# The opening of a two-phase transformer block: who sums the first squares, and in which order the first block's side work runs

**Profile.** How to read it: one execution, slowest core, us unless ns; L and a number is a source line. 1 busy time by engine, 2 the same in 40 slices (tenths; PEclk the granted TensorE clock), 3 DMA queues, 4 the chain that set the end, 5 groups by cost and what they waited for, 6 DMA issues and landing times. The chain is left out here.

```text
span 1972.8 us, 25496 instructions
## 1 busy us (share of the span) xinstructions
PE 1876.5 (95%) x8382; PEld 829.6 (42%) x8382; DVE 1421.0 (72%) x1785; ACT 926.9 (47%) x1416; POOL 927.1 (47%) x645
## 2 busy tenths in 40 slices
PE   6789999999999999999999999999999999999796
PEld 2334444444444444444444444444444444443342
DVE  6989767868866876786786686654667766776865
ACT  5564335234424423523533431221676676676573
POOL 2756435224323523522432331311677878878674
PEclk9989999999999999999999999999999999999998
DMA  8320320211112112021111121213301011011011
GB/s 304 106 86 12 112 74 12 87 52 32 54 36 69 39 57 72 11 86 53 30 54 36 48 65 33 87 47 125 115 22 65 1 65 65 21 43 43 0 44 64
DMA packets 71158, 119.55 MB, mean 61 GB/s; under 512 B 5009, under 2 KB 32657, under 8 KB 69649
## 3 DMA queue, kind: packets, MB, share of 16 engines
q1 hardware_dynamic: 71056, 118.40, 18.0%
HBM read 80.11 MB, written 38.27 MB: 60 GB/s over the span
## 5 line engine op out<-in xcount | busy, mean ns | idle before, releaser
L718 PE MATMUL bank<-Y,wsw 128*128 128x512 f16 x3072 | 687.7, 380 | 19.9 <-ACT late L925 11.7
L1120 POOL TENSOR_TENSOR late<-late 128x512 f16<-128x512 f32 x128 | 183.6, 1434 | 621.7 <-ACT late L933 620.9
L718 PEld LDWEIGHTS bank<-Y,wsw 128*128 128x128 f16 x3072 | 298.5, 98 | 391.7 <-ACT late L925 15.1
L2104 DVE SCALAR_TENSOR_TENSOR f_A<-bank,gu_s,f_A 128x512 f32<-128x512 f32 x352 | 260.1, 743 | 171.8 <-ACT f_A L1923 158.7
L695 PE MATMUL bank<-late,wout 128*128 128x512 f16 x1536 | 352.6, 379 | 1.6 <-POOL late L1120 1.6
L1998 POOL TENSOR_TENSOR f_A<-f_A 128x512 f32<-128x512 f32 x176 | 260.3, 1479 | 127.9 <-DVE f_A L2104 127.7
L1923 ACT ACTIVATE f_A<-bank,gu_s 128x512 f32<-128x512 f32 x338 | 231.4, 686 | 159.6 <-PE bank L1855 142.1
L1814 PE MATMUL bank<-f_HH,f_down_hi 128*128 128x512 f16 x704 | 268.1, 382 | 10.4 <-POOL f_HH L2015 9.8
L645 PE MATMUL bank<-H,wqkv 128*128 128x512 f16 x1008 | 227.8, 384 | 10.4 <-ACT H L785 6.6
L695 PEld LDWEIGHTS bank<-late,wout 128*128 128x128 f16 x1536 | 150.1, 98 | 190.8 <-issue 15.5
L1188 DVE TENSOR_TENSOR late<-late,bank 128x512 f32<-128x512 f32 x128 | 87.4, 683 | 197.9 <-PE bank L718 192.1
(11 more groups left out here) (207 smaller groups left out, 2181.4 us busy)
## 6 DMA issues: line engine op xcount, KB each, us to landing
X<-xT SPq DMA_DIRECT2D x14, 1024.0 KB, 5.5
room<-packed SPq DMA_DIRECT2D x48, 176.0 KB, 2.4
h_scratch<-X SPq DMA_DIRECT2D x8, 1024.0 KB, 4.4
f_X<-x_scratch SPq DMA_DIRECT2D x8, 1024.0 KB, 5.6
x_scratch<-X SPq DMA_DIRECT2D x28, 256.0 KB, 2.7
h_scratch<-SQ SPq DMA_DIRECT2D x28, 256.0 KB, 2.6
outT<-f_X SPq DMA_DIRECT2D x7, 1024.0 KB, 4.2
room<-wswT SPq DMA_DIRECT2D x4, 1024.0 KB, 5.4
```

The lines of the kernel that those rows point to most:

```text
L718: mm = nc.tensor.matmul(out[:], wsw[:, pw, k, col:col + P], Y[:, px, k, :], start=(k == 0 and pw == 0 and px == 0), stop=(k == DT - 1 and ...
L1120: nc.gpsimd.tensor_tensor(UG[:, j % 2, 1, :], G, UG[:, j % 2, 0, :], ALU.subtract).then_inc(UG_low, 1)
L2104: nc.vector.scalar_tensor_tensor(a, EV[ev_bank(j, m, steps)][:], gu_s[:, which * I_T + j, g:g + 1], a, ALU.mult, ALU.add).then_inc(by_dve, 1)
```

**Starting point.**

| what | value |
|---|---|
| time, median of 3 runs (lowest to highest) | 1972.22 us (1971.51 to 1974.57) |
| the profiled execution's own time | 1974.62 us |
| its span | 1972.8 us |
| TensorE (PE) busy | 1876.5 us, 95% |
| VectorE (DVE) busy | 1421.0 us, 72% |
| ScalarE (ACT) busy | 926.9 us, 47% |
| GpSimd (POOL) busy | 927.1 us, 47% |
| PE busy in 0 to 140 us of the span | 101.57 us |
| PE busy in 140 to 300 us | 153.87 us of 160 |

**Reference program.**

```python
def _rms(x):
    return x * jax.lax.rsqrt(jnp.mean(x * x, axis=-1, keepdims=True) + EPS)
mod = (_silu(c) @ wmod).reshape(c.shape[0], 6, 1, -1)
sa, ca, ga, sb, cb, gb = (mod[:, i] for i in range(6))
h = _layernorm(x) * (1 + ca) + sa
q, k, v = jnp.split(_rms(h) @ w_qkv.T, 3, axis=-1)
w = jnp.exp(_rms(k))
y = jax.nn.sigmoid(_rms(q)) * (jnp.cumsum(w * v, axis=1) / (jnp.cumsum(w, axis=1) + 1e-06))
u, g = jnp.split(y @ w_swiglu.T, 2, axis=-1)
x = x + ga * (h + u * jax.nn.silu(g) @ w_out.T)
h = _layernorm(x) * (1 + cb) + sb
x = x + gb * ffn(h)
...
```

**Change tried.**

- GpSimd no longer adds the squares of k and q of block 0; `reduce_qk` on TensorE sums the four squared tiles and the epsilon tile by five f32 matmuls with the ones. The four squares get four buffers.
- Block 0's reciprocals of the k and q roots, and block 0's and 1's of the variance, lie in PSUM banks (`EARLY_DEV`); so do the row that modulation multiplies by (`C_BANK`) and the ones that the first scans read (`RUN_BANK`), which ScalarE copies there.
- The 1 that is added to `mod[:, CA]` is added by ScalarE, in place of VectorE.
- `modulation(1)` on VectorE moves from behind the inverse of the h root to the end of the early code.
- The low part of the V weights is made by VectorE in place of GpSimd. GpSimd makes those of `PU[1]`, `PG[1]` and `PU[2]` in the first iteration, in place of ahead of it; the high part of `PU[2]` moves there as well.
- On TensorE the early reductions of block 0's loop stand behind other groups (0, 3, 5, 9 in place of 1, 4, 6, 9), on ScalarE the split of the Q weights, a square root and some weight splits stand earlier, and two DMA issues of the first iteration change places.

```diff
@@ -156,14 +156,18 @@
                       (KSQ, 0): O_BANK[0], (KSQ, 1): R_BANK[QSQ]}
-        EARLY_DEV = {(VAR, 1): LATE[0], (HSQ, 0): LATE[2], (HSQ, 1): SQ2[:, 1, :]}
+        EARLY_DEV = {(VAR, 0): bank[2][:], (VAR, 1): O_BANK[1][:], (KSQ, 0): O_BANK[0][:], (QSQ, 0): R_BANK[QSQ][:],
+                     (HSQ, 0): LATE[2], (HSQ, 1): SQ2[:, 1, :]}
+        C_BANK, RUN_BANK = bank[6], bank[2]
         EH = [LATE[1], SQ2[:, 0, :]]
...
         RING = [SQ[0][:, 0, :], SQ[0][:, 1, :], SQ2[:, 0, :], SQ2[:, 1, :]]
-        QK_RING = {(KSQ, 0): [SQ[1][:, c % 2, :] for c in range(DT)], (QSQ, 0): [SQ[1][:, c % 2, :] for c in range(DT)],
+        FOUR = [SQ[1][:, 0, :], SQ[1][:, 1, :], LATE[3], HR[:]]
+        QK_RING = {(KSQ, 0): FOUR, (QSQ, 0): FOUR,
                    (QSQ, 1): LATE, (KSQ, 1): [SQ[f][:, i, :] for f in (1, 0) for i in range(2)]}
@@ -325,9 +330,9 @@
         LANDED = {PG[1]: PG[0], PO[1]: PO[0], PG[2]: PG[1], PO[2]: PU[2], PU[3]: PG[2], PG[3]: PO[2], PO[3]: PU[3]}
-        HIGHS = [PK, PV, PQ, PU[0], PG[0], PO[0], PU[1], PU[2], PG[1], PO[1], PG[2], PO[2], PU[3], PG[3], PO[3]]
-        POOL_LOWS = [PK, PV, PQ, PU[0], PG[0], PO[0], PU[1], PG[1], PU[2], PO[1], PG[2], PO[2], PU[3], PO[3]]
-        DVE_LOWS = [PG[3]]
+        HIGHS = [PK, PV, PQ, PU[0], PG[0], PO[0], PU[1], PG[1], PO[1], PU[2], PG[2], PO[2], PU[3], PG[3], PO[3]]
+        POOL_LOWS = [PK, PQ, PU[0], PG[0], PO[0], PU[1], PG[1], PO[1], PU[2], PG[2], PO[2], PU[3], PO[3]]
+        DVE_LOWS = [PV, PG[3]]
@@ -475,11 +480,11 @@
             def first_iteration():
+                load_x(2)
                 load_piece(PG[2])
-                load_x(2)
-                load_piece(PO[2])
                 load_h(0, 0)
                 load_h(0, 1)
+                load_piece(PO[2])
                 load_piece(PU[3])
@@ -595,7 +600,10 @@
                 elif kind == HSQ:
-                    pe.wait_ge(root[0], b + 1 if early(b) else 2 * b + 1)
+                    if early(b):
+                        pe.wait_ge(scaled, DT * (b + 1))
+                    else:
+                        pe.wait_ge(root[0], 2 * b + 1)
                 elif isinstance(b, int) and b == 0 or kind == MEAN and early(b):
@@ -604,6 +612,8 @@
                     pe.wait_ge(root[FAMILY[kind]], 2 * b)
+                    if kind == QSQ and early(b):
+                        pe.wait_ge(q_norm, DT)
                     if kind == MEAN and not (isinstance(b, int) and b <= 2):
@@ -633,6 +643,21 @@
+            def reduce_qk(kind):
+                for c in range(DT + 1):
+                    if c < DT:
+                        pe.wait_ge(squared[1], DT * nth_squares(kind, 0) + c + 1)
+                    else:
+                        pe.wait_ge(eh_ready, 1)
+                    if c == 0:
+                        bank_read(kind, 0)
+                    mm = nc.tensor.matmul(sum_bank(kind, 0)[:], ones[:], QK_RING[kind, 0][c] if c < DT else EH[0],
+                                          start=c == 0, stop=c == DT)
+                    if c in (1, 2):
+                        mm.then_inc(sq_sum[1], c)
+                mm.then_inc(reduced[1], 1)
@@ -654,12 +679,14 @@
                     qkv_group(b, n, QKV_BANK[n % 4])
-                    if b == 0 and n in (1, 4):
-                        reduce_tiles({1: VAR, 4: HSQ}[n], n == 1)
-                    if b == 0 and n in (6, 9):
-                        reduce(*{6: (KSQ, 0), 9: (HSQ, 1)}[n])
+                    if b == 0 and n in (0, 3):
+                        reduce_tiles({0: VAR, 3: HSQ}[n], n == 0)
+                    if b == 0 and n == 5:
+                        reduce_qk(KSQ)
+                    if b == 0 and n == 9:
+                        reduce(HSQ, 1)
                     if b == 1 and n == 0:
-                        reduce(QSQ, 0)
+                        reduce_qk(QSQ)
                     if b == 1 and n == 2 * DT - 1:
@@ -789,15 +816,10 @@
                 act.wait_ge(qkv_out, QKV * b + n + 1)
-                if (kind, b) == (QSQ, 1):
-                    act.wait_ge(eh_added, 2)
-                elif (kind, b) == (KSQ, 1):
+                if (kind, b) == (KSQ, 1):
                     act.wait_ge(sq_sum[0], 3 * (nth_squares(HSQ, 1) + 1))
-                    act.wait_ge(sq_sum[1], 6)
-                elif c >= 2:
-                    act.wait_ge(sq_sum[1], 3 * use + c - 1)
-                elif use:
-                    act.wait_ge(sq_sum[1], 3 * use - 1 + c)
+                if use:
+                    act.wait_ge(reduced[1], 1 if use == 1 else 2)
                 nc.scalar.activation(QK_RING[kind, b][c], buf[:, c, :], ACT.Square).then_inc(squared[1], 1)
@@ -875,6 +897,8 @@
                     early_square_qk(KSQ, 1, K, c)
+                    if c == 1:
+                        sqrt(QSQ, 1)
@@ -934,14 +958,14 @@
                 first = isinstance(b, int) and b == 0
-                highs = {0: PO[1], 5: PG[2], 6: PO[2], 8: PU[3], 9: PG[3], 11: PO[3]} if first else {}
+                highs = {0: PO[1], 3: PU[2], 5: PG[2], 6: PO[2], 8: PU[3], 9: PG[3], 11: PO[3]} if first else {}
                 if s2:
...
                         s2_copies(b + 1)
-                    sqrt(QSQ, b + 1)
                     if not first:
+                        sqrt(QSQ, b + 1)
                         sqrt(KSQ, b + 1)
@@ -993,10 +1017,14 @@
             nc.scalar.activation(c_silu_row, c_silu_row, ACT.Silu).then_inc(c_silu, 1)
+            act.wait_ge(c_silu, 1)
+            nc.scalar.activation(C_BANK[:], c_silu_row, ACT.Copy).then_inc(c_silu, 1)
             act.wait_ge(const_ready, 1)
...
             split(PK)
+            act.wait_ge(mod_summed, first_cols)
+            nc.scalar.activation(mod[:, CA], mod[:, CA], ACT.Identity, bias=1.0).then_inc(ca_ready, 1)
             sqrt(VAR, 0)
@@ -1005,11 +1033,11 @@
             sqrt(VAR, 1)
+            split(PQ)
             for c in (0, 1):
...
             early_square(HSQ, 0)
-            split(PQ)
             for c in range(DT):
@@ -1018,22 +1046,22 @@
                 early_modulate(1, c)
+            act.wait_ge(root[0], 3)
+            nc.scalar.activation(RUN_BANK[:], run[:], ACT.Copy).then_inc(run_ready, 1)
             sqrt(KSQ, 0)
...
             split(PU[0])
+            split(PG[0])
             s2_exp(0)
...
                 early_square_qk(QSQ, 0, Q, c)
-                if c == 1:
-                    split(PG[0])
             split(PO[0])
...
             s2_exp_q(0)
-            split(PU[2])
             act.wait_ge(gu_scales_loaded, 16)
@@ -1075,7 +1103,7 @@
                         nc.gpsimd.tensor_tensor(RS[f][:], RS[f][:], EH[b], ALU.add).then_inc(eh_added, 1)
-                        pool.wait_ge(eh_added, use + 1)
+                        pool.wait_ge(eh_added, use - 1)
                     pool.wait_ge(squared[f], DT * use + c + 1)
@@ -1121,7 +1149,7 @@
                 norm = not (isinstance(b, int) and b == 0)
-                lows = {} if norm else {1: PO[1], 6: PG[2], 7: PO[2], 9: PU[3], 12: PO[3]}
+                lows = {} if norm else {0: PU[1], 1: PG[1], 4: PO[1], 5: PU[2], 6: PG[2], 7: PO[2], 9: PU[3], 12: PO[3]}
                 if norm:
@@ -1130,10 +1158,7 @@
                     early_add_squares(QSQ, 1)
-                    split_low(PU[1])
-                    split_low(PG[1])
                     early_add_squares(KSQ, 1)
-                    split_low(PU[2])
                 for j in range(FT):
@@ -1158,15 +1183,9 @@
-            pool.wait_ge(H_low, DT)
-            split_low(PV)
             split_low(PQ)
-            early_add_squares(KSQ, 0)
             early_add_squares(HSQ, 1)
             split_low(PU[0])
-            early_add_squares(QSQ, 0)
-            pool.wait_ge(root[1], 2)
             split_low(PG[0])
@@ -1267,11 +1286,11 @@
                 for c in range(DT):
-                    times(K[:, c, :], K[:, c, :], DEV[KSQ], k_norm)
+                    times(K[:, c, :], K[:, c, :], dev(KSQ, b), k_norm)
...
                 for c in tiles:
-                    times(Q[:, c, :], Q[:, c, :], DEV[QSQ], q_norm)
+                    times(Q[:, c, :], Q[:, c, :], dev(QSQ, b), q_norm)
@@ -1280,7 +1299,9 @@
                     first = isinstance(b, int) and b == 0
-                    nc.vector.tensor_tensor_scan(buf[:, c, :], run[:], buf[:, c, :],
+                    if first:
+                        dve.wait_ge(run_ready, 1)
+                    nc.vector.tensor_tensor_scan(buf[:, c, :], RUN_BANK[:] if first else run[:], buf[:, c, :],
                                                  start if first else carry[:, which, c:c + 1],
@@ -1495,11 +1516,11 @@
-                dve.wait_ge(c_silu, 1)
+                dve.wait_ge(c_silu, 2)
                 dve.wait_ge(wmod_loaded[part], 16 if part == 0 else 16 * DT)
...
                     if part == 0:
-                        row_, by = wmod_first[:, i * DT * P:(i + 1) * DT * P], c_silu_row
+                        row_, by = wmod_first[:, i * DT * P:(i + 1) * DT * P], C_BANK[:]
```

(16 more changed lines are left out.)

**Effect.** Run time stayed within half a per cent, down by 0.36%.

The changed kernel takes 1965.7 us (median of 7 runs, 1964.2 to 1967.75) against 1972.4 us (7 runs) of the kernel before beside it: the ratio is 0.9964, with a 95% interval of 0.9953 to 0.9974. That is 6.7 us saved where 14 were forecast, and 1965.7 lies just inside the range given, 1950 to 1966. The profiled execution took 1967.75 us, its span is 1966.0 us, 6.8 under the span before.

What follows compares the result with a forecast made beforehand. Ahead of 131 us VectorE's long chain, not TensorE, was taken as the limit. Savings of some 17 us, against perhaps 2 us of VectorE idling and 1 us on GpSimd, gave 1958 us, between 1950 and 1966.

Steps and rivals of the forecast that it cites:

- the first iteration takes three more low parts on GpSimd, perhaps 1 us: First iteration: three further low parts made there by GpSimd add perhaps 1 us.
- The way to the other side that I named: Late splits of PU[1], PG[1], PU[2] and loads behind them hold the first iteration up 20 us; 1977 us; slower 0.04.
- TensorE's sums: Early code: five tiles cost 4.7 us where one cost 1; twice that is 7 us, mostly in TensorE's idle time.
- The addition of 1 on ScalarE: Early VectorE chain: without the addition, 3.91 us beside a GpSimd low part, the first reciprocal starts about 2 us earlier.
- The low parts of block 1 without GpSimd beside them: Early code: four low parts took 8.06 us, some 5 more than undisturbed; only 1 us or so lies on the k path.
- The four modulation products leave the chain: Early VectorE chain: about 5.5 us saved; behind the early code they stand beside TensorE's first MLP groups.
- The scans with their ones in PSUM: Early code: scans of k, 7.65 us, lose 2 to 3 us, those of v as much.
- The low tile of y: Early code: this 4.55 us tile loses about 3.5 us when PU[1] is no longer split beside it.
- The later q root with 2 us of idle time: Early code: the q root comes later and may leave VectorE idle for 2 us.
- That the end keeps what the first iteration leaves: From the first MLP on TensorE is nearly full, so what the early chain saves the end should keep.

**Why the prediction was near for the early code and wrong about the first iteration.**

The main cause of the measured outcome: the early code saved 15.0 us, and the first iteration lost 8.8 of them, because the low parts of PU[1], PG[1] and PU[2], 4 to 5 us each, moved into its early steps on GpSimd. There were four low parts then where PO[1] had been alone, and beside three of them (PU[1], PO[1], which PG[1] had pushed back, and PU[2]) a VectorE operation that reads two SBUF tiles took 3.7 to 3.9 us longer than before. PG[1] held the scaling of v as PO[1] had done. VectorE's work from its first tile of the MLP to ScalarE's split of PG[2] went from 50.1 to 60.9 us, and the three held operations, 11.3 us longer in all, are the whole of it (the scaling of v got 0.55 us shorter). With the low part of PU[2] alone put ahead of the iteration the kernel took 1961.74 us, 12.3 under the kernel before; with PU[1] given to VectorE as well, 1960.48 us, 13.6 under; the change as it is saves 6.7. So two of the three bring back 6.9 of the 8.8 us. PG[1] was in the first iteration in every run, and what it costs by itself no run shows.

**The step that failed** is the one that read "the first iteration takes three more low parts on GpSimd, perhaps 1 us". It cost 8.8 us. GpSimd had the time: in the kernel before it was idle for 3.7 to 6.9 us ahead of four of its pieces of the first iteration. But the price leaves out what stands on VectorE beside a low part, though the kernel before showed it twice, an addition of 1 that took 3.91 us and a low tile that took 4.55, and though the relief from this was counted in the early code. In the kernel before only one of the three had held VectorE for long, PU[1] beside the low tile of y; PG[1] and PU[2] ran mostly beside reciprocals, at 116.66 and 132.47 us, which took 3.34 and 3.35 us as others did. The move put them beside operations that they hold. The way to the other side that I named, the late splits holding the first iteration up, was the right place at the wrong size, 8.8 us and not 20, and by another path: what counted was not that the parts came late (with PO[1] made earlier TensorE no longer waited for it, and the kernel took 1966.83 us) but what VectorE lost beside them.

The Trainium skill, page "SBUF — State Buffer", section "SBUF: two separate sides", says that VectorE and GpSimd share a pair of SBUF ports as an exclusive lock: an operation of VectorE with two SBUF inputs and a GpSimd operation that reads SBUF exclude each other for the whole instruction. The traces agree: a product of 0.68 us took 4.54 beside a low part of 4.51. Two SBUF tiles are not the only case in these traces: the addition of 1 reads one tile, and it took 3.91 us beside a low part of 4.45.

**The early code.** The forecast was 17 us less 2 for TensorE's sums; measured were 15.03. That the two meet is luck: the products of k and v lost 5.5 us that had not been counted, and the other parts together came out better by as much.

- The addition of 1 on ScalarE: forecast 2 us, the first reciprocal came 2.35 us earlier. Right.
- The low parts of block 1 without GpSimd beside them: forecast 5 us off 8.06, of which the sum counted 1 on the k path; measured 2.74 us, 5.3 off. Right, and the k root came 3.2 us earlier (58.01 for 61.17 us), this and the addition together.
- The four modulation products leave the chain: forecast 5.5 us. The k reciprocal did come 0.6 us behind its root in place of 7.1, but the move was not needed for it: with them put back the first MLP started at the same place within 0.1 us, and the kernel took 1967.03 us. In the kernel before three of the four took 1.75 us each beside GpSimd's adds; put back in the changed one they took 0.7 each, in 3.9 us in which VectorE waits for the k root anyway.
- The scans with their ones in PSUM: forecast 4 to 6 us for both, measured 7.4 (4.55 us each, for 7.65 and 8.81).
- The low tile of y: forecast 3.5 us, measured 3.9 (0.68 us for 4.55).
- The later q root with 2 us of idle time: it did not come, VectorE was still at its carries when the root was there.
- Not foreseen: the products of k and v, which now stand beside two low parts of GpSimd, took 7.93 us for 2.48.

**TensorE's sums.** The forecast was 4.7 us for the five tiles of a sum, mostly in TensorE's idle time. They took 4.29 us. With GpSimd adding the squares again the k reciprocal came 3.4 us earlier, but the products of k and v took 2.15 us longer and the first MLP came 0.8 us earlier only; the kernel took 1964.9 us, not told apart from the change. So moving the sums to TensorE brought nothing of its own beside the other moves. It may still have been one of two ways to the same end: with the sums moved GpSimd is quiet where the modulation products stood, and with the products moved nothing stands there. Each was undone alone, and no run undid both.

**That the end keeps what the first iteration leaves** held: the lead was 6.27 us in the second iteration and 6.8 at the end.

**What to carry to other kernels.**

Before work is moved to an engine that is idle, look at what its neighbour does in that place: here GpSimd's idle time was free beside a reciprocal, and three instructions of 4 to 5 us each cost VectorE 3.7 to 3.9 us beside its work on two SBUF tiles. Where one operand of VectorE could be put in PSUM, the pair ran side by side here: four scans with their ones in PSUM took 4.55 us beside a low part of 4.08. When a wait goes and the time stays, stop following TensorE's waits and measure the stretch of the engine that is full: here one length on VectorE sorted the changed kernel and its six variants, from 54.1 us (13.6 us saved) over 57 (11.2 and 12.3) to 61 (6.6 to 8.8), while the waits changed places.

**What the runs showed of the hardware that I had not expected.**

- What VectorE lost went with the place of its operands. Four normalisations of k took 2.48 us beside GpSimd's adds and low part with the reciprocals in PSUM (block 0), and 6.21 us beside a low part with them in SBUF (block 1). Scans with their ones in PSUM took 4.55 us for four while GpSimd made a low part of 4.08 us beside those of v, and the four of v in the first iteration, with SBUF ones, took 6.02 us beside a GpSimd operation of 1.77, and 9.78 with a low part of 4.97 as well. The ones are f32 in PSUM and bf16 in SBUF, and no run changed the place of one operand alone.
- A wait of TensorE can cost more than its length: behind the wait of 4.68 us, 12 matmuls took 5.15 us in place of 2.75, with a granted clock of 0.83 in that stretch of 20 us, so in part at the lower of its two levels (1.2 and 2.4 GHz). It did not always: behind a wait of 2.36 us 12 matmuls took 2.76 us in this kernel, and 4.24 with PO[1] made earlier. And a wait that goes is not won: with PO[1] made earlier, where the wait of 4.68 us was gone, TensorE waited 5.17 us ahead of step 7 in place of 1.69.
- Executions of the same early code, or of one with the modulation products back in their place, differ by over 1 us in when it starts (the first reciprocal at 20.1 to 21.5 us), but from the second variance reciprocal to the first MLP five traces agree within 0.15 us (77.55 to 77.68; a sixth, with a better clock in between, has 76.14). A local interval settles differences that a median of four runs can't.
